# Sixteen expert blocks among the rest of the last two batches, weight loads in pieces, the key tile laid out by head

## The chip, the core and the metric

The kernel runs as one program on one core of a Trainium2 chip. Its engines work side by side, each through its own list of instructions in order, and wait for each other on semaphores: TensorE (PE; PEld is its weight loading) multiplies, VectorE (DVE) and ScalarE (ACT) work on the results, GpSimd (POOL) does small arithmetic and issues the indirect transfers and the accumulating ones, SyncE (SP) issues most other transfers (DMA). The metric is the time of one execution in device microseconds (us), as the median of several. The profile comes from one more execution.

## What is computed

Sixteen images become 49 patch tokens each; with a class token and 128 text tokens a batch has T = 178 rows of C = 192 numbers. One attention layer and one mixture-of-experts layer follow, each behind a layer norm and added to its input. All is float32.

```
h = tokens(x, W, b, cls) ++ txt                      # (16, 178, 192)
h = h + attention(layernorm(h))                      # 12 heads of 16
n = layernorm(h)
logits = n @ router_w.T + small biases of n          # 8 experts
g, idx = top_k(logits, 2); gates = softmax(g)
for each expert p:
    W1 = w_fast1 + m_gate1 * w_slow1 + h_fast1       # 192 x 768
    W2 = w_fast2 + m_gate2 * w_slow2 + h_fast2       # 768 x 192
    acc += gates_p * (square(relu(n @ W1 + b1)) @ W2 + b2)
out = h + acc
```

## The kernel before

**Steps.** After a start that makes patches and turns weights, `run_steps` runs `step(s)` for s from -2 to 21 on every engine. In step s batch s is projected (`f`), batch s-1 gets its scores and their maxima (`g`), batch s-2 its transposed scores, exponentials and values (`bk`), batch s-3 its output projection, its sum and second norm (`r1`), and batch s-4 its router (`r0`). A step has twelve units `u`, which fix what stands where in each engine's list. From s = 18 on there is no attention left: steps 18 to 21 drain the last batches through norm, router, ranks and scatter. A step is named here by s; it ends with ACT's copy of line 921.

**Between SP and PE.** The scores of batch s-1 (line 574) need `qpack` and `kdiag`, which SP fills in the step before by nine transfers from `qk_hi` and `qk_lo` (`spread_heads`, lines 421 and 425), after ACT has written them in units 2 and 3. `kdiag` has its zeroes between the two heads of a pair: `[98, PAIRS, 2, T]`. The negated maxima follow by line 449 from `mT` and are waited for by the transposed scores.

**Experts' weights.** W1 and W2 of each of 8 experts are made in SBUF from three sources of 1152 KB (384 + 192 + 576 KB) each: SP loads `w_fast` into `experts` (`load_fast`, line 387) and `w_slow` into the only staging tile `stage_s` (`load_slow`, line 391); POOL adds `h_fast` to `experts` by an accumulating transfer (`load_hebb`, line 1367); DVE adds `m_gate` times `stage_s` (`expert_part`, line 1072, which ups `up_prep` and `down_prep`). `weight_turn` gives every third step to an expert: FAST at s = 3e-5, HEBB and slow at 3e-3, DVE's two parts at 3e-1 and 3e. POOL issues all three `h_fast` pieces near the start of an even step and at the end of an odd one.

**Routing.** Two batches make a pair k. DVE picks two experts for each token (`route`), POOL sums counts (`cum`), PE turns them into ranks, DVE into row numbers, and eight indirect transfers a pair (`scatter`, line 1373) put the normed rows into `slots`, an area in DRAM with a region of its own for each expert.

**Blocks.** After the steps PE counts, DVE makes the tables `tabi` (for each block its first row and its expert, and the regions' ends), SP writes eight pads of 128 empty rows behind the regions, waits for all scatters and loads the first tile. Then 52 blocks of 128 rows run: SP loads `xs` (line 487), PE transposes it (726), multiplies by W1 (737, 742) and by W2 (753), ACT copies and takes relu (930, 940), DVE copies the block's W1 to `up_w` (1287), squares (1283), adds b2 and scales (1291, 1296), POOL adds the rows to the output by an indirect transfer (`add`, line 1454), which waits for the add before it. PE is one block ahead with the first layer.

## Time and profile before

| | us |
|---|---|
| median of 3 runs (lowest, highest) | 741.12 (739.28, 743.54) |
| the profiled execution | 737.77 |
| its span, from the first instruction to the last | 736.0 |

| engine | busy us | share |
|---|---|---|
| PE | 597.2 | 81% |
| PEld | 502.6 | 68% |
| DVE | 408.4 | 55% |
| ACT | 304.1 | 41% |
| POOL | 282.0 | 38% |

Times in all rows are counted from the span's start. A row of a timeline gives the start, the length, engine and line, the operation with its tiles, and in brackets how long the engine had been idle before it and what ended that. The program's three parts are the start (to about 107 us), the steps with attention (to 421.9 us), and drain and blocks. The granted clock is that which TensorE was given, as a share of its full speed.

### The profile page before, as it was taken

Reading aid. Unit: us, or ns where it says so; the run is one execution under the profiler, and the core shown is the slowest. Engines: PE = TensorE matmul, PEld = TensorE weight load, DVE = VectorE, ACT = ScalarE, POOL = GpSimd, SP = SyncE. Lnnn points to the kernel's source line nnn. Section 1 sums busy time; section 2 is a strip of 40 time slices with the busy share of each in tenths; the row PEclk is TensorE's granted clock in tenths of the full one; section 3 lists DMA queues with packets and bytes.
Section 4 is the critical chain, followed back from the end, with each engine's and each line's share of the span. In section 5 each row is a group of like instructions: output and inputs, shape, how many; then the busy total and the mean of one; then the engine's idle time right before and its main releaser. Section 6 shows DMA issues by size and latency. Waiting matters only on the chain. (4 is left out here: it accounts for less than half of the span.)

```text
span 736.0 us, 15380 instructions
## 1 busy us (share of the span) xinstructions
PE 597.2 (81%) x4518; PEld 502.6 (68%) x4519; DVE 408.4 (55%) x1174; ACT 304.1 (41%) x959; POOL 282.0 (38%) x390
## 2 busy tenths in 40 slices
PE   0840579969979996999999845389999999999991
PEld 0740466757657774777776645389999999999991
DVE  0452345845755885576887455235555555555551
ACT  1300114633533664444565421045555555555550
POOL 5031300220452375264556476313333333333332
PEclk9985577995976999667999975699999999999997
DMA  9664772483563557555637553313222222222221
GB/s 263 217 157 118 136 159 69 116 179 84 84 160 92 125 146 140 146 94 141 169 91 160 141 99 88 89 33 45 43 43 43 43 43 43 43 43 43 43 23 16
DMA packets 81802, 73.74 MB, mean 100 GB/s; under 512 B 16858, under 2 KB 73778, under 8 KB 81698
## 3 DMA queue, kind: packets, MB, share of 16 engines
q1 hardware_dynamic: 54840, 52.66, 27.3%
q0 software_dynamic: 25536, 19.66, 18.3%
q10 hardware_dynamic: 1376, 0.82, 0.6%
q8 instruction: 24, 0.39, 0.2%
q14 instruction: 26, 0.21, 0.1%
HBM read 45.42 MB, written 16.55 MB: 84 GB/s over the span
## 5 line engine op out<-in xcount | busy, mean ns | idle before, releaser
L1454 POOL DMA_INDIRECT out_rows<-work,gate_row x52 | 90.3, 1737 | 168.7 <-DVE work L1296 83.0
L850 ACT ACTIVATE probs<-pT 89x356 f32<-89x356 f32 x192 | 88.6, 464 | 151.3 <-PE pT L588 151.2
L1129 DVE TENSOR_REDUCE mx<-pS 89x2 f32<-89x356 f32 x192 | 96.1, 520 | 73.3 <-PE pS L574 71.8
L753 PE MATMUL pV<-experts,vboth 128*128 x624 | 111.2, 327 | 0.9 <-DVE work L1291 0.9
L574 PE MATMUL pS<-kdiag,qpack 96*89 96x356 f32 x192 | 78.4, 412 | 36.4 <-DMA kdiag<-qk_lo 27.1
L753 PEld LDWEIGHTS pV<-experts,vboth 128*128 128x128 f32 x624 | 100.4, 190 | 2.2 <-issue 1.5
L1283 DVE TENSOR_TENSOR vboth<-stage_s 128x384 f32<-128x384 f32 x104 | 58.1, 559 | 56.3 <-ACT stage_s L940 56.3
L1373 POOL DMA_INDIRECT slots<-slot_rows,rowi x64 | 63.3, 990 | 27.8 <-issue 25.9
L588 PE MATMUL pT<-qpack,kdiag 98*89 98x178 f32 x384 | 72.1, 281 | 1.1 <-DMA qpack<-mT 0.4
L930 ACT COPY xn2T<-pX 128x128 f32<-128x128 f32 x52 | 13.9, 267 | 134.4 <-PE pX L727 134.4
L574 PEld LDWEIGHTS pS<-kdiag,qpack 96*89 96x89 f32 x192 | 36.6, 193 | 46.5 <-DMA kdiag<-qk_lo 28.7
L588 PEld LDWEIGHTS pT<-qpack,kdiag 98*89 98x89 f32 x384 | 62.8, 180 | 7.8 <-issue 3.4
L737 PE MATMUL pS<-xn2T,up_w 128*128 128x128 f32 x312 | 61.7, 280 | 3.0 <-ACT sxt L932 2.9
L606 PE MATMUL pQ<-probs,vboth 89*32 89x178 f32 x512 | 63.1, 370 | 0.0
L737 PE MATMUL pT<-xn2T,up_w 128*128 128x128 f32 x312 | 60.8, 277 | 0.0
L1287 DVE COPY up_w<-experts 128x1158 f32 x52 | 39.8, 766 | 29.4 <-issue 29.4
L737 PEld LDWEIGHTS pS<-xn2T,up_w 128*128 128x128 f32 x312 | 49.4, 192 | 5.7 <-ACT sxt L932 3.5
L1354 POOL TENSOR_SCALAR rs<-mv 89x2 f32<-89x2 f32 x32 | 8.1, 254 | 107.6 <-issue 67.9
L742 PE MATMUL pS<-sxt,up_w 64*128 64x128 f32 x312 | 49.2, 292 | 0.0
L742 PE MATMUL pT<-sxt,up_w 64*128 64x128 f32 x312 | 49.2, 292 | 0.0
L1408 POOL TENSOR_TENSOR rnm<-rss,powers 89x2 f32<-89x2 f32 x16 | 21.9, 1369 | 69.5 <-DVE rss L1183 69.5
L940 ACT ACTIVATE stage_s<-pS,up_w 128x128 f32<-128x128 f32 x156 | 46.0, 366 | 5.6 <-PE pT L742 4.4
(243 smaller groups left out, 1283.7 us busy)
## 6 DMA issues: line engine op xcount, KB each, us to landing
xs<-slots SPq DMA_DIRECT2D x52, 97.0 KB, 1.9
experts<-in_L_ffn_w_fast SPq DMA_DIRECT2D x8, 576.0 KB
stage_s<-in_L_ffn_w_slow SPq DMA_DIRECT2D x8, 576.0 KB, 11.2
experts<-in_L_ffn_h_fast POOLq DMA_DIRECT2D x8, 576.0 KB, 20.3
qpack<-qk_hi SPq DMA_DIRECT2D x32, 133.5 KB, 3.1
kdiag<-qk_hi SPq DMA_DIRECT2D x64, 66.8 KB, 3.0
experts<-in_L_ffn_w_fast SPq DMA_DIRECT2D x8, 384.0 KB
stage_s<-in_L_ffn_w_slow SPq DMA_DIRECT2D x8, 384.0 KB
```

Source lines behind the costliest of these rows:

```text
L574: mm(pS[u % 2][0:HT, 0:2 * T], qpack[g % NBUF][0:96, p, a * HT:(a + 1) * HT], kdiag[g % NBUF][0:96, p, :, :], start=True, stop=True).then_ ...
L588: last = mm(pT[u % 2][0:HT, hh * T:(hh + 1) * T], kdiag[bk % NBUF][0:98, p, hh, a * HT:(a + 1) * HT], qpack[bk % NBUF][0:98, p, :], start= ...
L606: last = mm(dst, vaug[bk % NBUF][:, a, h, :], probs[:, u % UR, hh, :], start=(a == 0), stop=(a == 1))
L737: mm(U[x_][par][:, p * 128:(p + 1) * 128], up_w[par][:, c0:c0 + 128], sxa[par], start=(p == 0), stop=False, skip_group_check=True)
L742: last = mm(U[x_][par][:, p * 128:(p + 1) * 128], up_w[par][rows, c0:c0 + 128], sxt[par][rows, :], start=False, stop=(p == 2), skip_group_ ...
L753: last = mm(pV[:, 0:C], hid[par][:, k * 128:(k + 1) * 128], experts[:, bass.ds(ew, 1), c0:c0 + C].rearrange("p a w -> p (a w)"), start=(k ...
L850: sc.activation(probs[:, u % UR].rearrange("p h t -> p (h t)"), pT[u % 2][0:HT, 0:2 * T], ACT.Exp).then_inc(ex_ok[u % UR], 1)
L940: ins = sc.activation(relu[par][:, k * 128:(k + 1) * 128], (pS if k < 3 else pT)[par][:, (k % 3) * 128:(k % 3 + 1) * 128], ACT.Relu, bias= ...
L1129: v.tensor_reduce(mx[:, :, pp, a], pS[u % 2][0:HT, 0:2 * T].rearrange("p (h t) -> p h t", h=2), AX.X, ALU.max).then_inc(mx_ok[u % UR], 1)
L1283: v.tensor_tensor(hid[par][:, i * HH:(i + 1) * HH], r_, r_, ALU.mult).then_inc(hid_ok, 1)
L1373: g.indirect_dma_start(slots_dram, bass.IndirectOffsetOnAxis(ap=rowi[:, c, a:a + 1], axis=0), slot_rows[:, a, c, :], None).then_inc(sc_don ...
L1454: g.indirect_dma_start(out, bass.IndirectOffsetOnAxis(ap=gate_row[r][:, 1:2].bitcast(U32), axis=0), ygate[r % 2], None, compute_op=ALU.add ...
```

## The change

It makes four edits in one.

1. **The key tile by head.** `kdiag` becomes `[98, 2, PAIRS, T]`, so that each of the six `kdiag` transfers writes runs of 534 numbers in place of 178.
2. **Weight loads in pieces.** `weight_turn` gives way to seven tables of steps. SP's slow loads are split into up (384 + 192 KB) and down (576 KB); POOL's `h_fast` likewise, each behind a wait for `m_in`, the landing of the step's last transfer from `mT`. Expert 0 is combined in step 0 (it was step -1 and 0), `load_fast(1)` goes from step -1 to 0, and POOL issues expert 0's `h_fast` ahead of its wait for DVE.
3. **Early blocks.** The counts after ten batches (pairs 1 to 5) are taken in step 15. In the last step (now s = 17) DVE makes `tabi_soon` from them: floor(count / 128) whole blocks for each expert. Sixteen such blocks run right after step 17; what steps 18 to 21 did for batches 14 and 15 stands in `rest(j)` behind block j on each engine. Blocks 8 to 11 carry DVE's tables for the other 36 (`lists`), and SP writes the pads ahead of tile 16.
4. **Room for it.** `sxa`, `hid`, `ysum` and `ygate` move to tiles that attention no longer uses; W2's product goes to `pQ` (it was `pV`); the 14 warming products ahead of the blocks go.

```diff
-        kdiag = [sb(f"kdiag{i}", [98, PAIRS, 2, T], F32R) for i in range(NBUF)]
+        kdiag = [sb(f"kdiag{i}", [98, 2, PAIRS, T], F32R) for i in range(NBUF)]
...
-        FIRST, LAST = -2, B + 5
...
+        FIRST, LAST = -2, B + 1
+        WARM_FILL = 22
+        SOON_PAIR, SOON = 5, 16
+        assert 128 * SOON <= TOPK * 2 * T * SOON_PAIR - 127 * E + 127 and SOON % 4 == 0
...
-        def weight_turn(s, off):
-
-            e, r = divmod(s - off, 3)
-            return e if r == 0 and 0 < e < E else None
-
-        FAST, HEBB, UP, DOWN = -5, -3, -1, 0
+        FAST_AT = {0: 1, 1: 2, 2: 3, 5: 4, 8: 5, 11: 6, 14: 7}
+        HEBB_UP_AT = {1: 1, 2: 2, 3: 3, 6: 4, 9: 5, 12: 6, 15: 7}
+        HEBB_DOWN_AT = {1: 1, 3: 2, 4: 3, 7: 4, 10: 5, 13: 6, 16: 7}
+        SLOW_UP_AT = {0: 1, 2: 2, 4: 3, 7: 4, 10: 5, 12: 6, 14: 7}
+        SLOW_DOWN_AT = {0: 1, 2: 2, 5: 3, 8: 4, 11: 5, 13: 6, 15: 7}
+        UP_AT = {0: 0, 2: 1, 4: 2, 6: 3, 9: 4, 12: 5, 14: 6, 16: 7}
+        DOWN_AT = {0: 0, 2: 1, 4: 2, 7: 3, 10: 4, 13: 5, 15: 6, 17: 7}
...
-                            sp.dma_start(k[32 * g + 16 * a:32 * g + 16 * a + 16, :, a, :].rearrange(
-                                "x (w c) t -> x w c t", w=2).bitcast(F32),
-                                tile[64 + 32 * a:96 + 32 * a].bitcast(F32)).then_inc(done, 16)
+                            sp.dma_start(k[32 * g + 16 * a:32 * g + 16 * a + 16, a].rearrange(
+                                "x (w c) t -> x w (c t)", w=2).bitcast(F32),
+                                tile[64 + 32 * a:96 + 32 * a].rearrange("x c t -> x (c t)").bitcast(F32)).then_inc(done, 16)
 
...
-                e = weight_turn(s, FAST)
-                if on(e) and e > 1:
-                    sp.wait_ge(hebb_in, 48 * (e - 1))
-                    load_fast(e)
-                e = weight_turn(s, HEBB)
+                e = SLOW_UP_AT.get(s)
                 if on(e):
                     sp.wait_ge(up_prep, e)
                     load_slow(e, slice(0, 2), slow_up_in)
+                e = SLOW_DOWN_AT.get(s)
+                if on(e):
                     sp.wait_ge(down_prep, e)
                     load_slow(e, slice(2, 3), slow_down_in)
+                e = FAST_AT.get(s)
+                if on(e):
+                    if e > 1:
+                        sp.wait_ge(hebb_down_in[(e - 2) % 2], 16 * turns(e - 2, 2))
+                        sp.wait_ge(hebb_up_in[(e - 2) % 2], 32 * turns(e - 2, 2))
+                    load_fast(e)
...
+            load_hR(B - 1)
...
+            sp.wait_ge(tab_ok, 1)
+            sp.wait_ge(sc_done, 128 * SOON_PAIR)
             for r in range(4):
                 load_tile(r, r, False)
-            with sp.Fori(1, BLOCKS // 4) as t:
+            for j in range(SOON):
+                if j == 2:
+                    store_out(B - 1)
+                if j + 4 == SOON:
+                    sp.wait_ge(tab_ok, 2)
+                    for e in range(E):
+                        row = sp.value_load(tabi[0:1, 2 * BLOCKS + e:2 * BLOCKS + e + 1], min_val=0, max_val=E * CAP)
+                        sp.dma_start(slots_dram[bass.ds(row, 128), :], empty[:]).then_inc(pad_done, 16)
+                    sp.wait_ge(pad_done, 16 * E)
+                    sp.wait_ge(sc_done, 16 * TOPK * 2 * B)
+                if j + 4 < SOON:
+                    load_tile(j + 4, j % 4, True)
+            with sp.Fori(SOON // 4, BLOCKS // 4) as t:
...
-            keep_warm(WARM_DRAIN)
...
+            def rest(j):
+
+                if j == 0:
+                    pe.wait_ge(xn2_ok, n(B - 2))
+                    transpose_rows(pV, xn2[:, (B - 2) % 4]).then_inc(x2T_ps, 1)
+                if j == 1:
+                    router(B - 2)
+                    ranks(B // 2 - 1, p_rank_late())
+                if j == 2:
+                    pe.wait_ge(rt_cp, n(B - 2))
+                    project_out(B - 1)
+                if j == 3:
+                    pe.wait_ge(xn2_ok, n(B - 1))
+                    transpose_rows(pV, xn2[:, (B - 1) % 4]).then_inc(x2T_ps, 1)
+                if j == 4:
+                    router(B - 1)
+                if j == 7:
+                    pe.wait_ge(rank_ok, B // 2 - 1)
+                    ranks(B // 2, p_rank_late())
+                    pe.wait_ge(rt_cp, n(B - 1))
+                    counts(B // 2, p_count_late())
+
+            pe.wait_ge(tab_ok, 1)
+            pe.wait_ge(o_cp, 2 * B)
+            transpose_slots(0, 0, 0, False)
+            up(0, 0, False)
+            transpose_slots(1, 1, 0, True)
+            for j in range(SOON):
+                ffn(j // 4, j % 4, j > 0)
+                rest(j)
...
+                    if s == LAST and u in (0, 3, 7):
+                        if u == 0:
+                            dve.wait_ge(cnt_cp, 1)
+                            dve.wait_ge(pv_ok[(UNITS - 1) % UR], un(B - 2, UNITS - 1))
+                        lists_soon((0, 3, 7).index(u))
...
+                    e = DOWN_AT.get(s)
+                    if on(e) and u == (4 if s > B else 11 if UP_AT.get(s) is not None else 8):
+                        combine_down(e)
...
+            def rest(j):
+
+                if j < 2:
+                    attended(B - 1, 2 * j)
+                    attended(B - 1, 2 * j + 1)
+                if j == 2:
+                    probe_squares(B - 2)
+                    rows_of_pair(B // 2 - 1, p_rank_late())
+                    for i in range(3):
+                        gate(i, B // 2 - 1)
+                    add_rows(B - 1)
+                    norm_aggregate(st2, mv2, ln2_st, ln2_mv, B - 1)
+                if j == 4:
+                    probe_squares(B - 1)
+                if j == 5:
+                    for i in range(8):
+                        route(i, B // 2)
+                if j == 6:
+                    for i in range(8, 17):
+                        route(i, B // 2)
+                if j == 7:
+                    rows_of_pair(B // 2, p_rank_late())
+                    for i in range(3):
+                        gate(i, B // 2)
+                if 8 <= j < 12:
+                    lists(j - 8)
...
+                def hebb():
+
+                    up_, down_ = HEBB_UP_AT.get(s), HEBB_DOWN_AT.get(s)
+                    if on(up_) or on(down_):
+                        pool.wait_ge(m_in[g_ % NBUF], 32 * turns(g_, NBUF))
+                    if on(up_):
+                        hebb_up(up_)
+                    if on(down_):
+                        hebb_down(down_)
...
+            hebb_up(0)
+            hebb_down(0)
+            pool.wait_ge(v_pre, PRE_SS)
+            g.tensor_tensor(r_sc[:, 1:2], r_sc[:, 0:1], powers[0:E, 2:3], ALU.pow).then_inc(g_pre, 1)
...
+            def rest(j):
+
+                if j == 2:
+                    rsqrt2(B - 1)
+                    slot_gates(B // 2 - 1)
+                if j == 3:
+                    probe_norms(B - 2)
+                if j == 4:
+                    probe_norms(B - 1)
+                if 2 <= j < 6:
+                    scatters(B // 2 - 1, 2 * j - 4, 2 * j - 2)
+                if j == 6:
+                    count_before(B // 2)
+                if j == 7:
+                    slot_tokens(B // 2)
+                    slot_gates(B // 2)
+                if 8 <= j < 12:
+                    scatters(B // 2, 2 * j - 16, 2 * j - 14)
```

POOL's list in step 6: its second norm, then `h_fast`, then counts. Before:

```order
70 L1359 TENSOR_TENSOR rs_1<-rs_1 89x2
71 L1367 DMA experts<-in_L_ffn_h_fast 128x768
72 L1367 DMA experts<-in_L_ffn_h_fast 128x1x384
73 L1367 DMA experts<-in_L_ffn_h_fast 128x6x192
74 L1394 TENSOR_TENSOR both<-hot 89x32
75 L1396 COPY cum<-cum 89x8
76 L1402 TENSOR_TENSOR cum<-cum,both 89x8 x4
77 L1408 TENSOR_TENSOR rnm<-rss,powers 89x2
78 L1416 CAST slot_rows<-tokf 89x4 x2
```

After; the number at a row's start is its place in the engine's list:

```order
74 L1643 TENSOR_TENSOR both<-hot 89x32
75 L1645 COPY cum<-cum 89x8
76 L1651 TENSOR_TENSOR cum<-cum,both 89x8 x4
77 L1659 TENSOR_TENSOR rnm<-rss,powers 89x2
78 L1666 CAST slot_rows<-tokf 89x4 x2
79 L1595 TENSOR_SCALAR rs_1<-mv_1 89x2
80 L1596 TENSOR_SCALAR rs_1<-mv_1 89x2
81 L1598 TENSOR_TENSOR rs_1<-rs_1,powers 89x2
82 L1600 TENSOR_TENSOR rs_1<-rs_1 89x2
83 L1609 DMA experts<-in_L_ffn_h_fast 128x768
84 L1609 DMA experts<-in_L_ffn_h_fast 128x1x384
```

The whole expert (three pieces, ahead of the counts) is gone from there; two pieces of the next expert stand at the end of the step, and the third comes a step later.

SP's list at the end of the steps (`hR` holds a batch's rows, `out_rows` the output). Before:

```order
207 L454 DMA out_rows<-hR 80x2x192
208 L454 DMA out_rows<-hR 9x2x192
209 L391 DMA stage_s<-in_L_ffn_w_slow 128x768
210 L391 DMA stage_s<-in_L_ffn_w_slow 128x1x384
211 L391 DMA stage_s<-in_L_ffn_w_slow 128x6x192
212 L477 TENSOR_LOAD tabi
213 L477 ISA x2
214 L478 ISA
215 L478 DMA slots<-empty 128x194
```

After:

```order
206 L448 DMA out_rows<-hR 80x2x192
207 L448 DMA out_rows<-hR 9x2x192
208 L431 DMA hR<-h_tokens 96x192 x2
209 L512 TENSOR_LOAD tabi_soon
210 L512 ISA x2
211 L517 ISA
212 L517 DMA xs<-slots 128x194
```

The tables and eight pads stood ahead of the first tile; now the early table and the tile follow the last rows loaded.

DVE's list where the last batch gets its sum (`hR<-pV,hR`), with the row numbers of the pair. Before, in step 18, without block work around it:

```order
601 L1194 TENSOR_TENSOR hR<-pV,hR 89x384
602 L1053 BN_STATS st_1<-hR 89x6 x2
603 L1210 TENSOR_SCALAR rinv<-edl 89x4
604 L1060 BN_AGGR mv_1<-st_1 89x2
605 L1061 BN_AGGR mv_1<-st_1 89x2
606 L1215 RECIPROCAL gates<-rinv 89x4
607 L1218 TENSOR_TENSOR gates<-gates,edl 89x4
608 L1234 TENSOR_TENSOR rank<-pV,kon 89x32
609 L1237 TENSOR_TENSOR rsel<-hot,rank 89x32 x2
610 L1240 TENSOR_REDUCE rowf<-rsel 89x8
611 L1244 SCALAR_TENSOR_TENSOR rowi<-rowf,kon 96x8
```

After, where the same work stands behind block 2:

```order
664 L1503 TENSOR_TENSOR vboth<-pQ,b_bc 128x192
665 L1508 TENSOR_SCALAR probs<-vboth,gate_row 128x192
666 L1234 TENSOR_TENSOR rsq<-rt 89x48
667 L1238 TENSOR_REDUCE rss<-rsq 89x2
668 L1314 TENSOR_TENSOR rank<-pR,kon 89x32
669 L1317 TENSOR_TENSOR rsel<-hot,rank 89x32 x2
670 L1320 TENSOR_REDUCE rowf<-rsel 89x8
671 L1324 SCALAR_TENSOR_TENSOR rowi<-rowf,kon 96x8
672 L1301 TENSOR_SCALAR rinv<-edl 89x4
673 L1306 RECIPROCAL gates<-rinv 89x4
674 L1309 TENSOR_TENSOR gates<-gates,edl 89x4
675 L1245 TENSOR_TENSOR hR<-pV,hR 89x384
```

Block 2's scaled rows come first, then the pair's rows, gates and the sum, and only then block 3's share of DVE.

## Rows read from the trace of the kernel before

**Rows 1.** the page: TensorE's granted clock in 40 slices, in tenths

```profile
PEclk9985577995976999667999975699999999999997
```

**Rows 2.** timeline, ScalarE: start us, us, the copy that ends each step

```profile
158.07 0.31 ACT L921 COPY work<-pR 128x178 f32<-128x178 f32 x1 [0.59 <-PE pR L606]
...
189.37 0.31 ACT L921 COPY work<-pR 128x178 f32<-128x178 f32 x1 [0.60 <-PE pR L606]
...
207.35 0.31 ACT L921 COPY work<-pR 128x178 f32<-128x178 f32 x1 [0.59 <-PE pR L606]
...
237.44 0.31 ACT L921 COPY work<-pR 128x178 f32<-128x178 f32 x1 [0.60 <-PE pR L606]
...
255.03 0.31 ACT L921 COPY work<-pR 128x178 f32<-128x178 f32 x1 [0.60 <-PE pR L606]
...
271.39 0.31 ACT L921 COPY work<-pR 128x178 f32<-128x178 f32 x1 [0.59 <-PE pR L606]
...
289.34 0.31 ACT L921 COPY work<-pR 128x178 f32<-128x178 f32 x1 [0.60 <-PE pR L606]
...
317.28 0.31 ACT L921 COPY work<-pR 128x178 f32<-128x178 f32 x1 [0.59 <-PE pR L606]
...
343.41 0.31 ACT L921 COPY work<-pR 128x178 f32<-128x178 f32 x1 [0.59 <-PE pR L606]
```

**Rows 3.** timeline, weight loads of TensorE: first scores of a step, idle [before]

```profile
163.56 0.22 PEld L574 LDWEIGHTS pS<-kdiag,qpack 96*89 96x89 f32 x1 [5.89 <-DMA kdiag<-qk_lo]
```

**Rows 4.** timeline, DMA issues of GpSimd and SyncE, steps 6 and 3

```profile
193.02 3.96 POOL L1367 DMA_DIRECT2D experts<-in_L_ffn_h_fast  x3 [0.36 <-issue]
...
196.94 7.15 SPq L425 DMA_DIRECT2D kdiag<-qk_hi  x4
...
133.25 3.63 SPq L425 DMA_DIRECT2D kdiag<-qk_hi  x4
```

**Rows 5.** one stretch: its us, busy us per engine, clock, DMA share, GB/s

```profile
195.00:200.00 5.00, 4.31 (x43) 3.20 (x42) 4.70 (x16) 3.72 (x10) 2.76 (x6) 1.00 0.92 131
```

**Rows 6.** timeline, start of the kernel: DVE and TensorE

```profile
71.15 1.02 DVE L1072 SCALAR_TENSOR_TENSOR experts<-stage_s,mg,experts 128x768 f32<-128x768 f32 x1 [6.32 <-DMA experts<-in_L_ffn_h_fast]
...
87.95 0.37 PEld L574 LDWEIGHTS pS<-kdiag,qpack 96*89 96x89 f32 x2 [7.88 <-DMA kdiag<-qk_lo]
```

**Rows 7.** the page: DMA issues, KB each, us to landing

```profile
qpack<-qk_hi SPq DMA_DIRECT2D x32, 133.5 KB, 3.1
...
kdiag<-qk_hi SPq DMA_DIRECT2D x64, 66.8 KB, 3.0
```

**Rows 8.** the chain, us from the start, end of the tables to first block

```profile
462.69 0.30 DVE tabi L1274
...
474.11 1.88 DMA xs<-slots
```

**Rows 9.** the chain, TensorE's second layer, of blocks 0 and 4

```profile
486.63 1.96 PE pV L753 x12
...
504.78 1.96 PE pV L753 x12
```

**Rows 10.** timeline, DVE: pair 7's routing begins

```profile
422.94 0.17 DVE L1085 TENSOR_SCALAR rinv<-rnm 89x4 f32<-89x4 f32 x1 [2.00 <-POOL rnm L1408]
```

**Rows 11.** the drain, a group of its lines, twenty blocks, and a wait in these

```profile
422.00:476.00 54.00, 23.50 (x126) 22.23 (x126) 23.49 (x85) 6.85 (x17) 34.13 (x56) 0.62 0.41 93
...
L1072 DVE SCALAR_TENSOR_TENSOR experts<-stage_s,mg,experts 128x384 f32<-128x384 f32 (+2 forms) x5 | 5.0, 1002 | 0.0
...
504.78:595.60 90.82, 90.76 (x746) 84.48 (x745) 53.11 (x139) 46.76 (x180) 35.30 (x20) 1.00 0.29 43
...
DVE up_w L1287 <- issue: 11.7, 20, 0.8
```

**Rows 12.** timeline, GpSimd: adds of two blocks, idle [before]

```profile
565.49 1.81 POOL L1454 DMA_INDIRECT out_rows<-work,gate_row  x1 [3.01 <-DVE work L1296]
...
570.11 1.55 POOL L1454 DMA_INDIRECT out_rows<-work,gate_row  x1 [2.81 <-DMA out_rows<-work,gate_row]
```

774 lines of the change are left out of this document (453 added, 321 removed).

## The prediction, made before the changed kernel had run

> **What bounds the kernel now.** I read the page's clock row first, then the ends of the steps, then the chain of waits, then the stretches of drain and blocks.
>
> TensorE's granted clock falls to some half of full speed, which is its lower level of 1.2 GHz, in slices 3 and 4, 9, 11 and 12, 16 to 18 and 23 to 25 (counted from 0, 18.4 us each) and nowhere else [rows 1]. The steps that end in such slices are the long ones. From end to end, steps 8 and 10 take 17.6 and 18.0 us and step 9 takes 16.4; step 5 takes 31.3, step 7 takes 30.1, step 11 takes 27.9 and step 12 takes 26.1 [rows 2]. Over 16.4 for an odd and 17.6 for an even step, that is 14.9 + 13.7 + 11.5 + 8.5 = 48.6 us. Each has TensorE standing for some 6 us just before: in step 5 the first scores wait 5.89 us for `kdiag` [rows 3]. So one stall costs about 6 us of waiting and 6 to 9 of half clock behind it; I price it at 14.5 where the whole of it falls into one step.
>
> Why `kdiag` is late stands in the issues: in step 6 `h_fast` is issued at 193.02, and the `kdiag` issue of the same step lasts 7.15 us, against 3.63 in step 3, which has none [rows 4]. In that stretch the transfers are busy 0.92 of the time at 131 GB/s [rows 5]. An expert's 1152 KB at that rate is 9 us. At the start the same transfer holds DVE for 6.32 us, and the first `kdiag` holds TensorE for 7.88 [rows 6].
>
> **Part 1, key tile by head: 0 us.** The `kdiag` pieces have half the bytes of the `qpack` pieces, which already write long runs, and take 3.0 us against 3.1 [rows 7]. If run length counted, `kdiag` should be slower for its bytes. By bytes alone the bound is some 1 us in each step in which `kdiag` is awaited, on either side, since TensorE now reads its weights in two distant halves; I take 0, as what makes it late is the other traffic. The Trainium skill ("DMA: Bandwidth & Descriptors", section "Why small descriptors are slow (HBM only)") says that transfers from SBUF to SBUF don't suffer the penalty of small descriptors; this speaks against a gain from this part and agrees with the rows, which show no difference. By a rule that priced runs in proportion the part would save more than zero; the sum doesn't use it.
>
> **Part 2, weight loads in pieces: -37 us.**
> Start: expert 0's `h_fast` no longer waits for DVE on POOL's queue, and `load_fast(1)` no longer shares the time with it. The two waits of [rows 6] sum to 14.2. I take 11.5 (bounds 6 and 14): the first goes whole, the second mostly, as `kdiag` will still come behind a slow load.
> Steps 1 and 2: they lie in the slices with 7 tenths [rows 1], with a late `kdiag` ahead of them. These lie behind the same traffic of expert 0, which now ends earlier; I take 3 us each, so 6 (0 to 10).
> Step 3: it now has no full pause. Experts 1 and 2 are loaded within steps 0 to 3 (fast, both `h_fast` pieces, slow), so 2.4 to 2.9 MB in each of steps 0 to 2; before, no step had over 2.3 and the next one had none. One stall is likely left here: +14.5, and step 5's stays as it is.
> Steps 7, 11 and 12: `h_fast` pieces are at most 0.59 MB, so some 4.5 us at the rate of [rows 5], and they follow `m_in`, when `spread_heads` of that step is over. Their excess of 13.7 + 11.5 + 8.5 = 33.7 goes. What hides the pieces then is the rest of a step of 16 us; what is late next is `mT` by its own short transfers.
> Sum: -11.5 - 6 + 14.5 - 33.7 = -36.7 us. The issue of three pieces takes GpSimd 3.96 us [rows 4]; it now stands at the end of its list of the step, so the counts and the sums of the norm no longer queue behind it, and behind the new wait for `m_in` stands only the next step's list. If a piece reached into the next step's `spread_heads`, that cover would be gone, and each time costs the 14.5.
>
> **Part 3, early blocks: -30.5 us.** Before, the tables are ready at 462.99 and the first tile lands at 475.99, 13.0 us later [rows 8]; the first block's second layer begins at 486.63, 10.6 after the landing. A block takes (504.78 - 486.63) / 4 = 4.54 us [rows 9]. After, tile 0 has landed before the steps end. Pair 7's routing begins on DVE at 422.94 in the times of before [rows 10] and takes some 4.5 us, then `up_w` and the first block follow; with the same 10.6 us the second layer begins at 438.0. That is 48.6 earlier.
> What must be paid back is the drain's own work. In the 54 us of drain DVE is busy 23.49, of which 5.0 are experts' weights, which go into the steps; 18.5 remain for the blocks. In twenty blocks DVE is busy 53.11, or 2.66 a block, and waits 0.6 for `issue` ahead of `up_w` [rows 11]. So a block has at most 4.54 - 2.66 - 0.6 = 1.3 us free, 15.6 over the 12 blocks that carry something, and at least 2.9 is added. At the other end nothing is hidden and 18.5 is added. The pieces come in lumps of 1 to 3 us, and blocks 2 and 7 have waits of PE on DVE and back within; I take 10. TensorE's own transposes, router, ranks and projection lie in the same blocks and mostly beside these lumps. GpSimd's adds run as a chain of their own at 570.11 - 565.49 = 4.62 us a block [rows 12]; each scatter between them can add 0 to 1 us, in 8 blocks. I leave that at 0 in the sum, as GpSimd is busy only 35.30 of 90.82 us [rows 11].
> Tile 16: the tables for it end on DVE behind block 11. TensorE wants it transposed 2.5 blocks or 11.4 us later. The 13.0 us of [rows 8] (eight values read, eight pads, a tile) are needed, and with half a block (2.3) by which the lists end behind the block's own work on DVE it is 15.3. So TensorE stands 4 us (0 to 8), and by the half clock that followed each stall above, another 4 (0 to 9).
> Sum: -48.6 + 10 + 4 + 4 = -30.6 us. The 14 warming products that go cost nothing: TensorE comes from full steps.
>
> **Part 4: 0 us.** The tiles that move are as large, and `pQ` is free after step 17. The one new guard, the bank and the `work` tile still in use by the last batch, is met by the last steps' rest behind blocks 0 to 2.
>
> **Sum.** 737.77 - 36.7 - 30.6 = 670.5 for the profiled execution, which lies 3.35 under the median of the runs; so 673.9, say 674.
>
> **Rivals.**
> *B, one or no early stall is left.* For: only [rows 4] with a whole expert at once shows the lengthened issue. Against: the first three steps carry more than any step of before. Without step 3's it is 674 - 14.5 = 659.5, without step 5's too 645; I put the case at 648.
> *C, pieces don't cure.* The engines may serve the pieces so slowly that they reach into the next `spread_heads`; 9 us of traffic per expert stays what it was [rows 5]. Two of the three cured stalls stay: 674 + 27 = 701. The Trainium skill ("DMA: Bandwidth & Descriptors", section "Queues, rings and completion order") says that each DMA engine serves its queue rows in turn; by it the `h_fast` row at POOL would slow SP's by about half for as long as it lasts, and 7.15 against 3.63 us agrees. Which of A to C holds depends on when a piece starts, not on this rule.
> *D, the adds bound the first sixteen blocks.* An add waits for the one before it (2.81 us) [rows 12]. With two scatters a block in between and rows of the same output traffic, the cycle grows by 1 us in 8 blocks and the lumps of DVE by the rest: 674 + 15 = 689.
> *F, part 3 doesn't do what it says.* `lists_soon`, expert 7's down half in unit 4 of the last step, or `h_fast` of it can hold DVE, and so the first block begins as late as the tables did: most of the 30.6 goes, 701 or so.
> *E, slower than before.* `h_fast` is now issued in 13 steps in place of 7, each behind `m_in`, and SP waits for `down_prep`, which DVE ups in unit 11, ahead of its next spread. If this waiting holds `kdiag` in five further steps, 5 x 14.5 = 72 us is more than the 67.3 gained: 746. It decides from five stalls on. The profile shows SP free between spreads, which speaks against it.
>
> **How the numbers follow.** The forecast A has 0.42, B 0.22, C 0.17, D 0.12, F 0.04, E 0.03. The predicted time is A's 674. The range takes A with its bounds, most of B, C and D: from 642 to 705. A measurement of this kernel can tell about 0.5% from no change. All cases but E lie under 737: faster by over 0.5% 0.95, within 0.5% 0.02, slower 0.03.
>
> **What the profile of after would show.** The clock row: 9s from slice 10 or so to the end but for one dip near tile 16; a low clock in steps 7, 11 or 12 would make C right. ScalarE's step ends: 16 to 18 us apart from step 6 on, the last some 37 us earlier than before. TensorE's waits for `kdiag`: in steps 3 and 5 and not behind. First second-layer product at about 400 in the new times. DVE's idle in the last step ahead of expert 7's down half: small, or F holds. Blocks 0 to 11 at 5.4 us in the mean, and later ones at 4.54 again; an add cycle beyond that with DVE idle would be D. A stall of 4 us at block 14 or 15. Wrong altogether would be the forecast if the long steps of before came from something else than late `kdiag`, for then they would stay with the stalls gone.

## The result, and the profile after

| | before | after |
|---|---|---|
| median, us | 742.33 (739.28 to 751.01) | 722.11 (718.35 to 725.02) |
| ratio | | 0.9714, 95% interval 0.9659 to 0.9770 |
| profiled execution, span | 736.0 | 721.2 |
| last attention step ends | 421.9 | 435.7 |
| from there to the end | 314.1 | 285.5 |

The change gains 20 us of the 67 that were forecast, and the measured time lies above the forecast range of 642 to 705. The split of the span names the half that failed: drain and blocks gain 28.6 us, where 30.6 were forecast; the steps, which were to gain 36.7, lose 13.8. The medians and spreads here are those of all executions, while the ratios with their intervals compare the quicker executions of each kernel. The split of the span is read from one execution each: profiled once more (after_again below), the same changed kernel ended its last attention step at 426.9 us and not at 435.7, so of the 13.8 lost in the steps some 9 differ from one execution to the next.

The page of after, TensorE's granted clock in the same 40 slices; it answers to [rows 1]:

```profile
PEclk9985565596899795899778588999999999999997
```

Up to the last step eleven of its slices stand at 7 or less, against ten before. The ends of the steps, on ScalarE's timeline (start us, us; steps 4 to 17), answer to [rows 2]:

```profile
166.65 0.31 ACT L1022 COPY work<-pR 128x178 f32<-128x178 f32 x1 [0.60 <-PE pR L688]
...
194.11 0.31 ACT L1022 COPY work<-pR 128x178 f32<-128x178 f32 x1 [0.60 <-PE pR L688]
...
212.28 0.31 ACT L1022 COPY work<-pR 128x178 f32<-128x178 f32 x1 [0.59 <-PE pR L688]
...
229.32 0.31 ACT L1022 COPY work<-pR 128x178 f32<-128x178 f32 x1 [0.60 <-PE pR L688]
...
253.47 0.31 ACT L1022 COPY work<-pR 128x178 f32<-128x178 f32 x1 [0.59 <-PE pR L688]
...
269.66 0.31 ACT L1022 COPY work<-pR 128x178 f32<-128x178 f32 x1 [0.60 <-PE pR L688]
...
296.53 0.31 ACT L1022 COPY work<-pR 128x178 f32<-128x178 f32 x1 [0.59 <-PE pR L688]
...
312.71 0.31 ACT L1022 COPY work<-pR 128x178 f32<-128x178 f32 x1 [0.59 <-PE pR L688]
...
330.67 0.31 ACT L1022 COPY work<-pR 128x178 f32<-128x178 f32 x1 [0.59 <-PE pR L688]
...
347.70 0.31 ACT L1022 COPY work<-pR 128x178 f32<-128x178 f32 x1 [0.59 <-PE pR L688]
...
374.84 0.31 ACT L1022 COPY work<-pR 128x178 f32<-128x178 f32 x1 [0.60 <-PE pR L688]
...
396.30 0.31 ACT L1022 COPY work<-pR 128x178 f32<-128x178 f32 x1 [0.91 <-PE pR L688]
...
418.27 0.31 ACT L1022 COPY work<-pR 128x178 f32<-128x178 f32 x1 [0.59 <-PE pR L688]
...
435.74 0.31 ACT L1022 COPY work<-pR 128x178 f32<-128x178 f32 x1 [0.59 <-PE pR L688]
```

| step | 3 | 5 | 7 | 8 | 10 | 11 | 12 | 14 | 15 | 16 | 17 |
|---|---|---|---|---|---|---|---|---|---|---|---|
| before, us | 15.5 | 31.3 | 30.1 | 17.6 | 18.0 | 27.9 | 26.1 | 17.6 | 16.1 | 15.7 | 13.0 |
| after, us | 22.7 | 27.5 | 17.0 | 24.2 | 26.9 | 16.2 | 18.0 | 27.1 | 21.5 | 22.0 | 17.5 |

Steps 7, 11 and 12 lose their excess as forecast: 13.1 + 11.7 + 8.1 = 32.9 us, against 33.7. But steps 8, 10 and 14 to 17, all of them clean before, get 6.6 + 8.9 + 9.5 + 5.4 + 6.3 + 4.5 = 41.2 us longer. By the end of step 4 the changed kernel is 8.6 us behind; step 5 gives 3.8 of that back.

What stands ahead of these steps is read from TensorE's weight loads, in brackets how long they waited and for what. These are the six pauses of after behind which the clock is low:

```profile
105.00 0.22 PEld L656 LDWEIGHTS pS<-kdiag,qpack 96*89 96x89 f32 x1 [4.12 <-DMA kdiag<-qk_lo]
...
170.58 0.22 PEld L656 LDWEIGHTS pS<-kdiag,qpack 96*89 96x89 f32 x1 [4.33 <-DMA kdiag<-qk_lo]
...
231.20 0.22 PEld L656 LDWEIGHTS pS<-kdiag,qpack 96*89 96x89 f32 x1 [2.28 <-DMA kdiag<-qk_lo]
...
272.73 0.22 PEld L656 LDWEIGHTS pS<-kdiag,qpack 96*89 96x89 f32 x1 [1.61 <-DVE mx L1399]
...
349.57 0.15 PEld L656 LDWEIGHTS pS<-kdiag,qpack 96*89 96x89 f32 x1 [2.27 <-DMA kdiag<-qk_lo]
...
393.86 0.50 PEld L640 LDWEIGHTS pV<-cum,kon 89*128 89x128 f32 x2 [4.71 <-DVE hR L1245]
```

Before, [rows 3] showed 5.89 us, and steps 7 and 11 had 5.06 and 6.04. The pause in step 5, which the forecast left where it was, is still 4.33 us. From step 8 on the waits for `kdiag` are 2.28 and 2.27 us, less than half of what they were, and the clock falls all the same: it is low from 231 to 245, 272 to 292, 350 to 371 and 391 to 415 us. Two of the six are no waits for `kdiag` at all.

Drain and blocks, timeline of TensorE: the first block's second layer, and the wait for tile 16; then two stretches, blocks 0 to 15 with what stands among them, and twenty later blocks (columns as in [rows 11]):

```profile
449.96 2.12 PE L814 MATMUL pQ<-experts,vboth 128*128 x12
...
534.85 0.18 PEld L787 LDWEIGHTS pX<-kon,xs 128*128 128x128 f32 x1 [5.26 <-DMA xs<-slots]
...
436.00:535.00 99.00, 81.02 (x635) 73.97 (x636) 57.54 (x185) 42.02 (x155) 49.56 (x60) 0.95 0.29 54
537.00:627.80 90.80, 90.74 (x750) 84.79 (x750) 52.53 (x138) 45.38 (x175) 32.84 (x19) 0.99 0.29 43
```

The first second layer begins 14.2 us behind the last step (forecast 16.1), and TensorE waits 5.26 us for tile 16 (forecast 4). From 449.96 to the end it is 271.2 us against 249.4 in before for the same 52 blocks [rows 9]: 21.8 us of rest and stalls, where 18 were put in.

### The profile page after: what moved, and what is told of

Read it like the earlier page. It is cut to its first block, busy times and chain, and to the rows that moved or that the text cites. A ratio compares the mean times of both kernels' runs of the same rounds, so it can differ in the third digit from the quotient of the medians.

```text
span 721.2 us, 15078 instructions
## 1 busy us (share of the span) xinstructions
PE 604.4 (84%) x4444; PEld 503.3 (70%) x4445; DVE 412.9 (57%) x1195; ACT 303.6 (42%) x959; POOL 281.9 (39%) x390
## 3 DMA queue, kind: packets, MB, share of 16 engines
q0 software_dynamic: 25536, 19.66, 18.9%
## 4 chain that ended last, share of the span: by engine, by line
PE 44%; DMA 22%; SPq 15%; issue 6%; DVE 6%; ACT 3%; POOL 2%; DVEq 1%; ACTq 0%; POOLq 0%
PE pQ L814 8%; DMA out_rows<-probs,gate_row 6%; PE pQ L688 5%; DMA hA<-h_tokens 4%; SPq L462 4%; PE pS L803 4%; PE pS L656 4%; PE pS L798 4%; PE pT L798 3%; DMA kdiag<-qk_lo 3%; SPq L411 3%; SPq L431 3%; PE pT L670 3%; PE pT L593 2%; PE pV L626 2%
## 5 line engine op out<-in xcount | busy, mean ns | idle before, releaser
L1739 POOL DMA_INDIRECT out_rows<-probs,gate_row x52 | 89.1, 1713 | 153.0 <-DVE probs L1508 68.8
L814 PE MATMUL pQ<-experts,vboth 128*128 x624 | 112.4, 330 | 0.9 <-DVE vboth L1503 0.9
L814 PEld LDWEIGHTS pQ<-experts,vboth 128*128 128x128 f32 x624 | 101.8, 192 | 2.1 <-issue 1.5
L1623 POOL DMA_INDIRECT slots<-slot_rows,rowi x64 | 68.0, 1063 | 21.3 <-issue 20.4
L798 PE MATMUL pS<-vboth,up_w 128*128 128x128 f32 x312 | 63.9, 288 | 5.9 <-issue 2.8
L1031 ACT COPY vboth<-pX 128x128 f32<-128x128 f32 x52 | 13.9, 267 | 125.2 <-PE pX L788 125.2
L798 PE MATMUL pT<-vboth,up_w 128*128 128x128 f32 x312 | 62.4, 283 | 0.0
L798 PEld LDWEIGHTS pS<-vboth,up_w 128*128 128x128 f32 x312 | 50.8, 198 | 9.5 <-issue 4.3
L798 PEld LDWEIGHTS pT<-vboth,up_w 128*128 128x128 f32 x312 | 49.5, 200 | 0.0
L803 PE MATMUL pS<-sxt,up_w 64*128 64x128 f32 x312 | 48.9, 291 | 0.0
L803 PE MATMUL pT<-sxt,up_w 64*128 64x128 f32 x312 | 48.9, 291 | 0.0
L1609 POOL DMA_DIRECT2D experts<-in_L_ffn_h_fast x16 | 19.5, 1375 | 73.6 <-DMA qpack<-mT 41.2
```

Source lines behind the costliest of these rows:

```text
L798: mm(U[x_][par][:, p * 128:(p + 1) * 128], up_w[par][:, c0:c0 + 128], sxa[par], start=(p == 0), stop=False, skip_group_check=True)
L803: last = mm(U[x_][par][:, p * 128:(p + 1) * 128], up_w[par][rows, c0:c0 + 128], sxt[par][rows, :], start=False, stop=(p == 2), skip_group_ ...
L814: last = mm(pQ[:, 0:C], hid[par][:, k * 128:(k + 1) * 128], experts[:, bass.ds(ew, 1), c0:c0 + C].rearrange("p a w -> p (a w)"), start=(k ...
L1623: g.indirect_dma_start(slots_dram, bass.IndirectOffsetOnAxis(ap=rowi[:, c, a:a + 1], axis=0), slot_rows[:, a, c, :], None).then_inc(sc_don ...
L1739: g.indirect_dma_start(out, bass.IndirectOffsetOnAxis(ap=gate_row[r][:, 1:2].bitcast(U32), axis=0), ygate[r % 2], None, compute_op=ALU.add ...
```

## Experiments

Ratios are to the kernel before, run beside each experiment on the same chip, with 95% intervals. Medians from different chips can't be compared to a few us: the kernel before itself had 747 to 751 us there, and 742 beside the changed kernel above. "Half clock" counts the microseconds up to the last attention step in which the granted clock lay under 0.75, in the one profiled execution. The changed kernel has 188 of them, the kernel before 148; 47 to 54 of them lie ahead of 107 us, in the start, in every kernel here. Times of pauses in the text are those at which they begin; in the rows a pause ends at the time shown.

**Part 1 alone.** The edit, on the kernel before, with the tile's shape and its readers turned likewise:

```diff
-    k[32 * g + 16 * a:32 * g + 16 * a + 16, :, a, :].rearrange("x (w c) t -> x w c t", w=2)
+    k[32 * g + 16 * a:32 * g + 16 * a + 16, a].rearrange("x (w c) t -> x w (c t)", w=2)
```

> Edit on the kernel before: part 1 alone, the key tile by head. Theory: 0, ratio 0.995 to 1.005, landing of kdiag's pieces as of qpack's. Rival: fewer and longer runs let kdiag land earlier behind h_fast, pauses shorter by 1 us or more and one of them gone: ratio 0.98 to 0.99.

748.5 us, ratio 1.0053 (0.9974 to 1.0133). Its page, DMA issues, KB and us to landing:

```profile
qpack<-qk_hi SPq DMA_DIRECT2D x32, 133.5 KB, 3.1
kdiag<-qk_hi SPq DMA_DIRECT2D x64, 66.8 KB, 2.9
```

2.9 us against 3.0 in [rows 7]: the layout is worth nothing that can be measured, as forecast. In its profiled execution the pauses in steps 5, 7 and 11 were 5.19, 3.42 and 5.12 us, each somewhat shorter than before, and that too left the time where it was.

**Part 2 alone.** The tables, pieces and waits of the changed kernel in the kernel before, nothing else:

```diff
-                e = weight_turn(s, HEBB)
-                if on(e) and s % 2 == 0 and s:
-                    load_hebb(e)
...
+                if on(up_) or on(down_):
+                    pool.wait_ge(m_in[g_ % NBUF], 32 * turns(g_, NBUF))
+                if on(up_):
+                    hebb_up(up_)
+                if on(down_):
+                    hebb_down(down_)
```

> Edit on the kernel before: part 2 alone, the seven tables, pieces and waits of the changed kernel; key tile, blocks and drain as before. Theory 1: the pieces shorten the waits for kdiag (5 to 6 us before, 2.3 and less after) but not their number, so the steps are as long as in the changed kernel within 5 us; less the pause of the early counts, which is not in it: last attention step ends 0 to 10 us later than before, the time is 735 to 748. Rival: the pieces do shorten the steps by 15 us or more and the early tables and counts of part 3 lengthened them again: 705 to 725.

749.0 us, ratio 0.9973 (0.9919 to 1.0027), half clock 193 us, last attention step at 442.1 us. The pieces by themselves give nothing. Three of the four late pauses stand in the same steps as in the changed kernel, 8, 10 and 14; the fourth is one of 5.91 us for `kdiag` in step 16, where the changed kernel waits at its early counts in step 15. So the time lost in the steps belongs to part 2 and not to the early tables and counts. Parts 3 and 4 were not run without part 2; that the whole gain is theirs is inferred from the split of the span and from this ratio.

**What the traffic costs.** Three kernels in which bytes are left out, by cutting each transfer to 8 rows:

```diff
-                    pool.dma_start(dst, src, accum_op=ALU.add)...
+                    pool.dma_start(*cut(e, dst, src), accum_op=ALU.add)...
...
+        def cut(e, dst, src):
+            if e == 0:
+                return dst, src
+            return dst[0:8], (src[0:1, 0:8] if src.shape[0] == 2 else src[0:8])
```

> Edit on the kernel before: h_fast of experts 1 to 7 cut to 8 rows of each piece. By the prediction's reading the pauses of 5.9, 5.1 and 6.0 us go, and with them what it priced: 3 x 13 to 15 = 40, ratio 0.945 to the kernel before. Rival: shorter pauses (DVE late behind the experts' sums, as the 0.95 us at 318) take their place and are followed by as much half clock: ratio 0.975 to 0.99.

> Edit on the changed kernel: of h_fast of experts 1 to 7 only 8 rows of each piece are added (the rest of these sums is left out); issues and waits stay. Theory 2: the pieces are issued 4 to 7 us ahead of the next step's spread (214.4 against 218.3 us in step 7) and need 8.2 us to land, so they hold kdiag in the steps behind them; without their bytes the pauses at 166, 229 and 347 us go, each with 14 to 21 us at half clock: 722 - 3 x 10 = 692, with the first steps' down to 680. Rival: the loads of w_fast and w_slow, which stand in SP's own queue ahead of the spread, are what makes it late, and the pauses stay: 710 to 722.

> Edit on the changed kernel: as light_h, and w_slow of experts 1 to 7 cut to 8 rows of each piece too, so only w_fast is left whole. Theory 2: as light_h within 6 us. Rival (SP's own loads): the pauses go only here, and the time lies 15 us or more under light_h.

| kernel | median, us | ratio | half clock, us |
|---|---|---|---|
| before without the bytes of `h_fast` | 689.3 | 0.9312 (0.9187 to 0.9437) | 100 |
| changed, without them | 706.4 | 0.9590 (0.9504 to 0.9675) | 139 |
| changed, without them and those of `w_slow` | 673.7 | 0.9139 (0.9067 to 0.9210) | 90 |

In the kernel before the prediction's reading holds: no pause over 1.2 us stands between 120 and 350 us, steps 4 to 15 take 16.1 to 18.0 us, and together 202.4 in place of 251.3. That is 48.9 us, just the 48.6 of excess that the prediction counted. The medians differ by 57 us, the ratio makes it 51.

In the changed kernel the same cut brings far less: 0.9590 against 0.9714 is 9 us, against the 0.9675 of after_again 6, and the intervals overlap; by the medians of different chips it is 16. Theory 2 had wanted 30 to 42 us; 706.4 lies nearer to the 710 to 722 of its rival. In its steps one pause by `kdiag` is left, at 102 us, but four others stand behind it. With `h_fast` gone, TensorE's weight loads of light_h wait for others:

```profile
226.17 0.23 PEld L661 LDWEIGHTS pS<-kdiag,qpack 96*89 96x89 f32 x1 [1.85 <-DVE mx L1404]
...
259.90 0.22 PEld L661 LDWEIGHTS pS<-kdiag,qpack 96*89 96x89 f32 x1 [1.64 <-DVE mx L1404]
...
342.55 0.15 PEld L661 LDWEIGHTS pS<-kdiag,qpack 96*89 96x89 f32 x1 [1.85 <-DVE mx L1404]
...
372.84 0.50 PEld L645 LDWEIGHTS pV<-cum,kon 89*128 89x128 f32 x2 [4.38 <-DVE hR L1250]
```

The last is at the early counts, behind a step in which SP loads `w_slow` and `w_fast` together; without the bytes of `w_slow` (light_hs) it is gone. Behind the third the clock stayed at 1.00, and step 14 took 18.9 us. So part 2 did two things: it shortened the waits behind `h_fast`, and it made new pauses of other kinds.

**What a short pause costs.** On the kernel before without `h_fast`'s bytes, whose steps 4 to 15 are clean, DVE was made late by filling tiles that nothing uses at that time:

```diff
+                    if s == 8 and u == 0:
+                        v.memset(up_w[0][:, 0:1000], 0.0)
+                    if s == 12 and u == 0:
+                        v.memset(up_w[0][:, 1000:UPC], 0.0)
+                        v.memset(up_w[1][:], 0.0)
+                        for i in range(4):
+                            v.memset(xs[i][:], 0.0)
```

> Edit on b_light_h, whose steps 4 to 15 run at full clock: DVE fills unused tiles ahead of its first maximum of two steps, 1000 columns (some 0.6 to 1 us) in step 8 and 2092 (twice that) in step 12, so that TensorE pauses there. Theory 1: a pause from about 1.5 us on costs 7 to 10 us of step length by the half clock behind it, nearly the same for the short and the long one; one under 1 us costs nothing. So step 12 becomes 25 to 28 us in place of 17.8, and step 8 either stays within 1 us or becomes 25 too. Rival: the loss is in proportion to the pause, 1 us and 2 us, and the clock stays at full speed.

702.9 us (0.9530, 0.9354 to 0.9705), against 689.3 (0.9312) without. Timeline of TensorE's weight loads, the ends of steps 7, 8, 11 and 12 on ScalarE, and two stretches behind a pause each:

```profile
178.39 0.15 PEld L579 LDWEIGHTS pS<-kdiag,qpack 96*89 96x89 f32 x1 [1.54 <-DVE mx L1134]
...
213.12 0.15 PEld L579 LDWEIGHTS pS<-kdiag,qpack 96*89 96x89 f32 x1 [1.55 <-DVE mx L1134]
...
290.31 0.22 PEld L579 LDWEIGHTS pS<-kdiag,qpack 96*89 96x89 f32 x1 [3.12 <-DVE mx L1134]
```

```profile
210.59 0.31 ACT L926 COPY work<-pR 128x178 f32<-128x178 f32 x1 [0.59 <-PE pR L611]
...
235.83 0.31 ACT L926 COPY work<-pR 128x178 f32<-128x178 f32 x1 [0.59 <-PE pR L611]
...
286.21 0.31 ACT L926 COPY work<-pR 128x178 f32<-128x178 f32 x1 [0.59 <-PE pR L611]
...
314.36 0.31 ACT L926 COPY work<-pR 128x178 f32<-128x178 f32 x1 [0.59 <-PE pR L611]
```

```profile
179.00:184.00 5.00, 4.31 (x38) 3.07 (x38) 4.93 (x17) 4.11 (x10) 3.34 (x5) 1.00 0.13 13
291.00:296.00 5.00, 5.00 (x26) 3.86 (x25) 3.59 (x11) 2.39 (x6) 2.38 (x3) 0.50 0.14 15
```

A pause of 1.55 us in step 8 made it 25.2 us in place of 17.6, one of 3.12 us in step 12 made it 28.2 in place of 18.0. Less the pauses, 6 and 7 us were lost to half clock: of these two the longer costs hardly more. Pauses that nobody put in agree. Less the pause itself, steps 8, 10 and 14 of after lost 4.3, 7.3 and 7.2 us behind pauses of 1.6 to 2.3, and steps 5, 7 and 11 of before 9.0, 8.6 and 5.5 behind pauses of 5.1 to 6.0.

The price isn't always charged: behind 1.54 us at 177 us in the same execution, a pause that came of itself, the clock stayed at 1.00. So it did behind 1.85 us in light_h, and behind 1.98, 2.13 and 2.16 us in three kernels further down (tuned_rows, tuned, norm_first). In all profiles here no pause above that, between the ends of steps 2 and 17, was without a stretch of half clock. The kernel before has a case far below: in step 12 a wait of under 1 us, and 21 us of half clock behind it. The same wait stands in b_light_h, and there the clock stayed at 1.00:

```profile
319.22 0.22 PEld L574 LDWEIGHTS pS<-kdiag,qpack 96*89 96x89 f32 x1 [0.95 <-DVE mx L1129]
...
280.13 0.15 PEld L579 LDWEIGHTS pS<-kdiag,qpack 96*89 96x89 f32 x1 [0.96 <-DVE mx L1134]
```

So the one wait doesn't decide it. What the two executions differ in is step 11: before had a pause of 6.04 us and half clock there, b_light_h had neither; b_kdiag, with a pause of 5.12 us there, has the fall in step 12 again. Where the pause of step 11 goes, step 12 is cured with it.

**The chain behind the new pauses.** light_hs still has two, at 204 and 313 us. Its timelines there, GpSimd, ScalarE (two rows), DVE, TensorE:

```profile
201.15 0.25 POOL L1600 TENSOR_SCALAR rs<-mv 89x2 f32<-89x2 f32 x1
...
202.79 0.99 ACT L930 ACTIVATE xn<-hR,rs 89x192 f32<-89x192 f32 x2 [1.07 <-POOL rs L1605]
...
204.03 0.69 ACT L982 ACTIVATE qk_hi<-pX,bqk 128x178 fp32r<-128x178 f32 x2
...
204.75 0.71 DVE L1412 SCALAR_TENSOR_TENSOR qk_lo<-pX,bqk,qk_hi 128x178 fp32r<-128x178 f32 x2 [1.15 <-ACT qk_hi L982]
...
206.26 0.22 PEld L661 LDWEIGHTS pS<-kdiag,qpack 96*89 96x89 f32 x1 [1.85 <-DVE mx L1404]
```

GpSimd comes to the second norm late behind its scatters; ScalarE waits 1.07 us for it, and its copies of the projections stand behind that in its list; DVE waits 1.15 us for these, and TensorE 1.85 for DVE's maximum. The test was to move the norm in GpSimd's list:

```diff
+                if on(r1):
+                    rsqrt2(r1)
                 if on(kp):
                     scatters(kp, 5, 8)
                 if on(k):
                     slot_tokens(k)
-                if on(r1):
-                    rsqrt2(r1)
```

> Edit on light_hs: in GpSimd's list of a step the second norm (rsqrt2) stands ahead of the last three scatters and the token numbers, not behind them. Theory 3: the two pauses that light_hs still has (1.85 us each, at 204 and 313) come through a chain: three scatters late, the norm late, ScalarE's copy of the normed rows late, its copies of the projections behind it in its list late, DVE's maximum late. With the norm first both go, and with them 14 us at half clock each: the steps of 24.7 and 24.8 us become 17, and 673.7 becomes 658. Rival: DVE's sum of the experts' down part (1.40 us in unit 8 of the same steps) is what makes it late, and the pauses stay within 0.5 us: 670 to 674.

Both pauses are gone and both steps take 17.6 us in place of 24.7 and 24.8: the chain is shown, and DVE's sum of 1.40 us, the rival, is not what did it. Much of the norm's lateness stands in GpSimd's own list: in light_hs it issues `h_fast` pieces at 184.11 us, ahead of the scatters, which begin 6.3 us into step 7, while in b_light_h, whose list has no pieces there, they begin 3.9 us into it. That was not tried by itself. The time did not follow, 678.9 us (0.9246, 0.9120 to 0.9372): the scatters are late now, ScalarE waits 5.65 us for one to land before it may fill `slot_rows`, and step 12 gets a pause of 4.09 us by that.

> Edit on the changed kernel: in GpSimd's list of a step the h_fast pieces come first, then the second norm, then the last three scatters and the token numbers. Theory 2 and 3 together: h_fast is issued 3 to 5 us earlier (209 in place of 214 us for step 6), so more of it has landed when the next step's spread begins at 218, and the norm is not late: one or two of the pauses at 229, 271 and 347 go, 722 becomes 702 to 712. Rival: pieces that are only 3 to 5 us earlier still cross the spread: 716 to 724.

With `h_fast` whole, and its pieces ahead of the scatters too (the same edit, and `hebb()` as first of the four), the trade costs the whole gain: 741.7 us, 1.0027 (0.9962 to 1.0093). The pause at 229 us is gone, but ScalarE waits for a scatter to land before it may fill `slot_rows`, and TensorE behind it; ScalarE and weight loads of norm_first:

```profile
241.07 0.83 ACT L955 COPY slot_rows<-xn 89x768 f32<-89x768 f32 x1 [6.21 <-DMA slots<-slot_rows,rowi]
...
242.32 0.18 PEld L688 LDWEIGHTS pQ<-probs,vboth 89*32 89x32 f32 x4 [4.64 <-ACT probs L968]
```

Four such pauses of 3.8 to 5.7 us stand there, with scatters that are issued late and behind an `h_fast` piece. Which of the two makes them land late stays open: light_hs_norm has the same wait, 5.65 us, with `h_fast` cut to 8 rows and its piece behind the scatters.

**Late rows, late counts.** The pause at 389 us of the changed kernel: SP's issue of `w_fast`, behind it that of the rows, and DVE's wait for these rows, which end 14 us after their issue began:

```profile
375.47 3.36 SPq L411 DMA_DIRECT2D experts<-in_L_ffn_w_fast  x3
...
378.96 4.78 SPq L431 DMA_DIRECT2D hR<-h_tokens  x1
...
393.25 0.55 DVE L1245 TENSOR_TENSOR hR<-pV,hR 89x384 f32<-89x384 f32 x1 [5.53 <-DMA hR<-h_tokens]
```

```diff
+                a3, r3 = batch(s + 1, -2), batch(s + 1, 3)
+                if on(a3):
+                    load_hA(a3)
+                if on(r3):
+                    load_hR(r3)
                 if s == 0:
```

> Edit on the changed kernel: SP issues the rows of the next step (hA and hR) at the end of a step ahead of the expert loads, not behind them. Theory 1: each pause of TensorE of one to a few us is followed by 14 to 24 us at half clock whatever its length, and two of the six pauses of the changed kernel's steps (1.6 us at 271 and 4.7 us at 389) come from rows that land late behind expert loads. These two go, with some 9 us of half-clock loss each and the pauses: 722 - 22 = 700. DVE's waits for hA of 8.8 and 4.6 us in the first steps shrink too. Rival: the late rows cost only their own few us and the clock falls for other reasons: 716 to 722.

```diff
+                    if s == 2 * SOON_PAIR + 6 and u == 2:
+                        pe.wait_ge(h2_ok, n(r1, 1))
+                        counts(SOON_PAIR, p_count())
...
-                    if s == 2 * SOON_PAIR + 6 and u == 0:
+                    if s == 2 * SOON_PAIR + 6 and u == 3:
```

> Edit on the changed kernel: TensorE's counts after ten batches stand in unit 2 of step 16, not in unit 10 of step 15 where they wait for the sum of the step's batch; the copy of them in unit 3. Theory 1 (a pause is followed by half clock whatever its length): the pause of 4.7 us at 389 goes and the low stretch of 24 us behind it too, in all 722 - 15 = 707. Rival: the late rows hold TensorE a little later anyway, and only the place of the pause moves: 719 to 723.

> Edit on the changed kernel: both of rows_first and counts_late. Theory 1: the pause at 389 can go only once, so little beyond rows_first, 697 to 702. If rows_first leaves that pause and counts_late takes it, the two add up, to about 695. Rival (pauses cost only their length): 712 to 718.

> rows_first once more, beside after_again. Theory 1 (each pause costs its half clock whatever causes it; late rows cause two of them): 0.97 of the changed kernel or less. Rival: the loads that now start 2 us later hold kdiag instead, and it is within 1% of the changed kernel.

> The changed kernel itself, unaltered, on the same chip as the three others of this call, as their base. Ratio to the kernel before 0.965 to 0.98.

| kernel | median, us | ratio | half clock, us |
|---|---|---|---|
| rows_first | 721.2 | 0.9573 (0.9457 to 0.9689) | 186 |
| counts_late | 731.2 | 0.9736 (0.9628 to 0.9844) | 191 |
| rows_counts | 723.8 | 0.9610 (0.9505 to 0.9716) | 201 |
| rows_first2, other chip | 723.5 | 0.9620 (0.9550 to 0.9691) | 198 |
| after_again, beside it | 724.3 | 0.9675 (0.9612 to 0.9739) | 176 |

The theory falls here as it was put. In rows_first the two pauses by late rows, at 271 and 389 us, are gone, but two by `kdiag` stand instead (2.88 us at 290 and 4.17 at 393), and the one of 2.27 us in step 14 has become 3.23. The loads start later there; that they are still on SP's queue at the next spread is the rival as it was expected, and the ratio agrees with it. Side by side rows_first2 can't be told from the changed kernel. In counts_late the pause moved from 389 to 394 us and to `kdiag` (5.25 us). In these four kernels the traffic is the same, and the order only chose who waited for it.

**Other tables.**

> Edit on norm_first: new tables. w_fast is loaded in two pieces too, no step issues more than two pieces of 576 KB on SP's queue from step 3 on (the changed kernel: three in steps 8, 11 and 14), at most one of h_fast, and DVE's sums stand in even steps, which have no scatters. Theory 1 to 3: rows and kdiag are no longer late together; three or more of the changed kernel's pauses go, 722 becomes 685 to 700. Rival: with pieces in every step, each step is at the edge and pauses appear elsewhere: 712 to 730.

Part of its edit, the tables of the pieces of `w_fast` and `h_fast`:

```diff
+        FAST_UP_AT = {0: 1, 2: 2, 4: 3, 6: 4, 8: 5, 10: 6, 12: 7}
+        FAST_DOWN_AT = {1: 1, 2: 2, 5: 3, 7: 4, 9: 5, 11: 6, 13: 7}
+        HEBB_UP_AT = {1: 1, 3: 2, 5: 3, 7: 4, 9: 5, 11: 6, 13: 7}
+        HEBB_DOWN_AT = {2: 1, 3: 2, 6: 3, 8: 4, 10: 5, 12: 6, 14: 7}
```

764.1 us, 1.0367 (1.0249 to 1.0485), half clock 233 us: the worst of all, and worse than its rival's 712 to 730. Each even step from 8 to 14 has a pause by `kdiag` of 4.1 to 4.9 us, and each has one behind its scatters, of 3.3 to 7.4.

> Edit on the changed kernel: in even steps GpSimd issues its h_fast piece ahead of the token numbers and the second norm (some 5 us earlier), in odd steps as before behind the scatters; the up pieces of experts 3 and 5 move from steps 3 and 9 to 4 and 10, their down pieces from 4 and 10 to 5 and 11. Theory 2 (a piece issued less than 8 us ahead of the next spread holds kdiag): the pauses at 166, 229 and 347 us go, 722 becomes 695 to 705. Rival: as with norm_first and even, others take their place: 715 to 730.

```diff
-        HEBB_UP_AT = {1: 1, 2: 2, 3: 3, 6: 4, 9: 5, 12: 6, 15: 7}
-        HEBB_DOWN_AT = {1: 1, 3: 2, 4: 3, 7: 4, 10: 5, 13: 6, 16: 7}
+        HEBB_UP_AT = {1: 1, 2: 2, 4: 3, 6: 4, 10: 5, 12: 6, 15: 7}
+        HEBB_DOWN_AT = {1: 1, 3: 2, 5: 3, 7: 4, 11: 5, 13: 6, 16: 7}
...
+                if s % 2 == 0:
+                    hebb()
                 if on(kp):
                     scatters(kp, 5, 8)
```

> tuned and rows_first together. If rows and pieces cause different pauses: 8 to 20 us under tuned. If SP's loads then hold kdiag: within 5 us of tuned or above it.

> Edit on tuned: w_fast of experts 3 to 7 is loaded in steps 3, 5, 7, 9 and 12 (tuned: 2, 5, 8, 11, 14), w_slow's up pieces of experts 4 and 6 in steps 6 and 13 (7 and 12), the down piece of expert 3 in step 6 (5), so that from step 1 on SP issues at most two pieces of 576 KB in a step, where three stood in steps 5, 8, 11 and 14. Theory: rows and kdiag that are late behind three pieces (pauses at 210, 269, 331 and 387 us of tuned) are in time; two or three of the four go, with 7 to 10 us each: 715 becomes 690 to 700. Rival: two pieces on SP's queue and one of h_fast are as bad as three: 710 to 720.

```diff
-        FAST_AT = {0: 1, 1: 2, 2: 3, 5: 4, 8: 5, 11: 6, 14: 7}
-        SLOW_UP_AT = {0: 1, 2: 2, 4: 3, 7: 4, 10: 5, 12: 6, 14: 7}
-        SLOW_DOWN_AT = {0: 1, 2: 2, 5: 3, 8: 4, 11: 5, 13: 6, 15: 7}
+        FAST_AT = {0: 1, 1: 2, 3: 3, 5: 4, 7: 5, 9: 6, 12: 7}
+        SLOW_UP_AT = {0: 1, 2: 2, 4: 3, 6: 4, 10: 5, 13: 6, 14: 7}
+        SLOW_DOWN_AT = {0: 1, 2: 2, 6: 3, 8: 4, 11: 5, 13: 6, 15: 7}
```

> spread and counts_late together. Theory: rows are in time in spread, so the place of the counts makes no difference: within 1% of spread. Rival: TensorE still waits there for the sum of the step's batch, and without that it is 8 to 14 us faster than spread.

| kernel | median, us | ratio | half clock, us |
|---|---|---|---|
| tuned | 715.0 | 0.9556 (0.9497 to 0.9614) | 170 |
| tuned_rows | 715.9 | 0.9593 (0.9529 to 0.9658) | 177 |
| spread | 716.5 | 0.9544 (0.9444 to 0.9643) | 164 |
| spread_counts | 707.9 | 0.9326 (0.9223 to 0.9429) | 166 |

An `h_fast` piece that starts some 5 us earlier does take the pauses at 229 and 347 us away, and tuned is 1.2% faster than the changed kernel beside it. It isn't the 3% expected: the pauses at 271 and 389 us stay, and others of 1.1 to 2.2 us for DVE and for late rows appear. With the rows first as well (tuned_rows) it is no faster, as the second of its expectations had it. Moving `w_fast` and three pieces of `w_slow` (spread) changed nothing further: the rival held. The pause at 271 us is gone in it, but others came.

One pause of 5.00 us at the ranks of step 16, again for late rows, is not in spread_counts, which has the lowest time of the kernels that compute everything: 0.9326 against 0.9675 of the changed kernel, each against the kernel before beside it. Between spread and spread_counts only the place of the counts differs. By ratio that is 2.3%, by the medians 1.2%, and the six executions of spread_counts lie between 693.8 and 718.4 us, those of spread between 706.2 and 725.6. Since the pause that is missing stands at the ranks and not at the counts, how much of it is that edit stays open.

Even in spread_counts 166 us of half clock are left, 116 of them behind 107 us. One of its falls, at 391 us, has no wait over 0.71 us in the 10 us ahead of it.

## Why the prediction was wrong, by its own steps

**The bound was read rightly for three stalls, not for the fourth.** That the long steps are half clock behind pauses was right, and b_light_h shows that the 48.6 us of excess that I counted in steps 5, 7, 11 and 12 come from `h_fast`: without its bytes steps 4 to 15 are 48.9 us shorter. But "Each has TensorE standing for some 6 us just before" was wrong for step 12, which has waits under 1 us by DVE. That row would have told that a pause need not be long.

**The step that failed is the one in part 2: "Their excess of 13.7 + 11.5 + 8.5 = 33.7 goes. [...] what is late next is `mT` by its own short transfers."** The first half came as summed (32.9). The second was a guess that nothing stood on, and what came next was 41.2 us in six other steps. The sum of part 2 was off by 50.5 us: these 41.2 and 18.3 at the start, less some 9 by which the other steps did better than forecast. Four things in the working led there:
- The pieces do follow `m_in`, "when `spread_heads` of that step is over", but the next step's spread is then only some 4 us away. In step 7, GpSimd and SP:

```profile
214.42 2.42 POOL L1609 DMA_DIRECT2D experts<-in_L_ffn_h_fast  x2 [0.43 <-issue]
...
220.05 4.01 SPq L462 DMA_DIRECT2D kdiag<-qk_hi  x4
```

   I took 4.5 us for a piece from a rate, that of all traffic together in [rows 5]; on after's page a transfer of 576 KB has 8.2 us to landing. The two issued here are 384 and 192 KB, and between 180 and 436 us such pairs took 4.9 and 13.5 us at the median. So a piece lies across the next spread. The page of before had already said that a rate was no guide: there the same 576 KB, queued behind the two other pieces, took 20.3 us, where I had 9 for all three. The two pages, DMA issues, after and then before:

```profile
experts<-in_L_ffn_h_fast POOLq DMA_DIRECT2D x8, 576.0 KB, 8.2
...
experts<-in_L_ffn_h_fast POOLq DMA_DIRECT2D x8, 576.0 KB, 20.3
```

   That this is what makes `kdiag` late is shown by light_h, where the pauses at 166, 229 and 347 us by `kdiag` are gone.
- The pauses by `kdiag` shrank from 5 or 6 us to 2.3. I had priced a stall as a unit and treated a shortened one as a removed one; b_pauses shows that 1.55 us cost 7.6.
- SP's three pieces in one step (steps 5, 8, 11 and 14) make the next rows late: DVE waits 1.76 us for `hA` and then makes an expert's sum of 1.00 us ahead of the pause at 271 us, and waits 5.53 us for `hR` ahead of that at 389. Both pauses go in rows_first, and the second also in light_hs. I had looked at the whole expert in one transfer and named its sum of bytes for steps 0 to 2, but not for these. That sum was misread as well: by the tables steps 0 and 1 carry 2304 KB, no more than the fullest steps of before, and only step 2 carries more, 2880.
- GpSimd's list of odd steps is full to the end with scatters and the second norm. A late norm reaches TensorE through ScalarE's list and DVE's maximum (light_hs_norm), and the issue of `h_fast` pieces now stands ahead of these scatters. I had costed the moved issues at nothing, and had named no cover for what stands behind them in the next step's list.

**The start** was to give 11.5 us, and steps 1 and 2 another 6; by the end of step 2 the changed kernel had lost 0.8 us. The first scores do come 4.5 us earlier, at 83.44 (87.95 in [rows 6]), and the wait of 6.32 us for `h_fast` is gone. But DVE waits 9.98 and 8.84 us for the rows `hA` there, where before it waited 7.73 and 4.29, and the clock stayed low from 105 to 146 us, where it recovered at 121 before. What stands in the way are SP's loads: without the bytes of `h_fast` step 2 still ends at 127.0 us (light_h), without those of `w_slow` too it ends at 113.7 (light_hs). The longer stretch of low clock need not be an effect of the change: b_kdiag, which loads as before, has it from 107 to 148. The profiled execution of before was one in which this stretch was short, and step 3's 15.5 us with it.

**Drain and blocks** came as forecast by term: the first block 1.9 us earlier than worked out, tile 16 late by 5.26 us for 4, and everything from the first second layer on, that wait included, 21.8 us for 18. DVE's wait for `h_fast` of expert 7 in the last step, the rival F, is there with 3.23 us. TensorE stands 3.16 us in the same step, and that is part of its 4.5:

```profile
425.82 1.42 DVE L1189 SCALAR_TENSOR_TENSOR experts<-stage_s,mg,experts 128x1152 f32<-128x1152 f32 x1 [3.23 <-DMA experts<-in_L_ffn_h_fast]
```

**Part 1 and part 4** at nothing: part 1 is shown (1.0053); part 4 was not tried alone. The prediction's doubt in part 1, that TensorE would read its weights in two distant halves, mistook the operand: in the scores the weights are `qpack` (96x89), and `kdiag` is what is multiplied by them.

**The rivals.** C, pieces that reach into the next spread with two stalls left, named the first cause and was priced at 701; it assumed that the number of stalls could only fall. E needed five further stalls to lose and took them to come from SP's wait for `down_prep`; in place of the three that went four came (at 229, 271, 347 and 389 us), by other ways. Part 2 alone, at 0.9973, neither gained nor lost. D, the adds as the bound of the early blocks, did not come: of their waits on GpSimd, between 440 and 540 us, those for the add before are

```profile
POOL out_rows L1739 <- DMA out_rows<-probs,gate_row: 5.7, 2, 3.1
```

which is 2.9 us in the mean, in two of 14 adds. The rule of the Trainium skill ("DMA: Bandwidth & Descriptors", section "Why small descriptors are slow (HBM only)") that copies within SBUF don't suffer from small descriptors agrees with the run of part 1 alone: 2.9 us against 3.0.

**The range** was too narrow on its upper side since all the cases kept or removed stalls of the old kind, and none but E added new ones. The time also differs from one execution to the next: the kernel before gave 733.7 to 759.5 us on one chip.

## What to carry to other kernels

Where a pause costs a stretch of half clock, count pauses and not their lengths: an edit that shortens one from 6 us to 2 has gained 4 us and left a part that is at least as dear. Traffic that is moved rather than removed needs, in each step, the sum of what is queued ahead of every transfer that someone waits for, and its landing time rather than its bytes over a rate. And before a gain is booked for a stall that goes, look in the steps that are clean now for who has little to spare.

## What the runs showed of the hardware

- Behind a pause of TensorE of 1.55 us the granted clock was 0.5 for 17 us, behind 3.12 us for 20, and behind one of 1.54 us in the same execution it stayed at 1.00 (b_pauses). Between the ends of steps 2 and 17, in all profiles here, the longest pause with the clock at 1.00 behind it was one of 2.16 us (norm_first, 361 us).
- Behind pauses of 1.6 to 4.1 us ahead of step 3's end it stayed low for 14 us in some executions (107 to 121) and for 41 in others (105 to 146, 107 to 148), with TensorE busy all the time; what decides between these I can't say.
- The fall at 391 us in spread_counts had waits of 0.71 us and less ahead of it, the one in step 12 of before 0.95, and 0.96 at the same place in b_light_h had none: the length of a single wait did not tell whether the clock fell.
- ScalarE waited up to 8.0 us for scatters to land where they were issued late and behind an `h_fast` piece (norm_first), and 5.65 us where the piece was small and behind them (light_hs_norm); in the steps of after, whose scatters stand ahead of the norm and the pieces, it had no such wait.
- A 576 KB accumulating transfer took 8.2 us to land, the same bytes of `w_slow`, plain, 5.8 (page of after). On the page of before, where each stands behind two other pieces of its expert, the same figures are 20.3 and 11.2.
